# Four transposes ahead of the last attention's second products, and the layer norm's scaled copy ahead of the division

### What is the reference?

```python
x = _layernorm(x + attn(x))                 # 16 heads of 16, window 128, prefix 16
x = _layernorm(x + xattn(x, ctx_1024))      # one head of 256, causal
# third part, here called x:
for e in range(4):                          # token groups of 64, with 256, 128, 64, 32 features
    xn = _layernorm(x[:, e*64:(e+1)*64], norm_w, norm_b)
    m = 256 // 2**e
    q, k, v = (xn[..., :m] @ w[:, :m].T + b for w, b in ((q_w, q_b), (k_w, k_b), (v_w, v_b)))
attn_out = softmax(q @ k.T / 16) @ v        # 8 heads of 32
# each group: out = attn_out[:, sl, :m] @ o_w[:m, :m].T + o_b[:m], padded, plus x
x = _layernorm(x + out)
```

### What was edited?

On TensorE the four transposes Z move ahead of the second half of C3_products, which now follows the third score tile and Z. On VectorE the four operations that write XN move ahead of divide3. No instruction is added or removed.

```diff
@@ vector engine
-                if on("C", t):
-                    divide3(c)
                 if on("C1", t):
                     dve.wait_ge(proj3, 4 * c1 + 1)
                     for rows, k, t0, t1 in NESTED:
                         nc.vector.tensor_scalar(XN[0:rows, k, t0:t1], bank_of("Z")[0:rows, k * S + t0:k * S + t1],
                                                 B3[0:rows, 0, k:k + 1], B3[0:rows, 1, k:k + 1],
                                                 ALU.mult, ALU.add).then_inc(xn_ready, 1)
+                if on("C", t):
+                    divide3(c)
@@ tensor engine
                 scores(0, 0)
                 scores(0, 1)
-                if on("C", t):
-                    C3_products(t, 1)
                 scores(0, 2)
                 if on("C1", t):
                     Z(t)
+                if on("C", t):
+                    C3_products(t, 1)
                 scores(1, 0)
```

### What does the profiler show before the change?

One profiled execution on the slowest core, in us unless ns is written; L12 is line 12 of the kernel. 1 busy time (PEld: TensorE's weight loads), 2 busy tenths in 40 slices (PEclk: granted clock), 3 DMA queues, 4 the chain that ended last, 5 costly groups with the idle time before them and its releaser, 6 DMA issues.

```text
span 751.9 us, 18018 instructions
## 1 busy us (share of the span) xinstructions
PE 667.4 (89%) x6177; PEld 493.8 (66%) x6192; DVE 487.9 (65%) x1802; ACT 349.4 (46%) x753; POOL 254.9 (34%) x444
## 2 busy tenths in 40 slices
PE   3285799999999999999999999999999999989664
PEld 3153577777776777677776777677777776657453
DVE  4254557686866687676867676777778586754432
ACT  2041444546363636445463646355554636354221
POOL 4040243434252433334342524324343425233010
PEclk9598999999999999999999999999999999999675
DMA  6945645437291826355372918264554627100000
GB/s 177 193 64 77 109 62 97 87 75 96 64 121 43 120 61 103 53 94 88 75 93 63 119 42 123 43 109 62 102 80 80 91 67 104 43 2 16 1 15 14
DMA packets 94510, 58.82 MB, mean 78 GB/s; under 512 B 5296, under 2 KB 89968, under 8 KB 94448
## 3 DMA queue, kind: packets, MB, share of 16 engines
q1 hardware_dynamic: 94448, 58.09, 45.1%
HBM read 41.30 MB, written 16.78 MB: 77 GB/s over the span
## 4 chain that ended last, share of the span: by engine, by line
PE 75%; DVE 12%; issue 6%; DMA 2%; ACT 2%; SPq 1%; POOL 1%; DVEq 0%; ACTq 0%; POOLq 0%
PE misc L792 10%; PE acc L792 7%; PE misc L798 7%; PE acc L992 6%; DVE rsum L689 4%; PE acc L1045 4%; PE misc L1068 4%; PE row_ps L859 4%; PE row_ps L792 3%; PE col_ps L965 3%; PE row_ps L875 2%; PE col_ps L1017 2%; DVE XN L760 2%; PE misc L924 2%; PE row_ps L854 2%
## 5 line engine op out<-in xcount | busy, mean ns | idle before, releaser
L392 POOL TENSOR_TENSOR parts<-rest,parts 128x512 bf16<-128x512 f32 x32 | 44.2, 1382 | 177.7 <-ACT parts L446 177.7
L656 DVE CUSTOM_DVE_ANT_0 unused<-row_ps,CST 128x256 f32<-128x256 f32 x256 | 92.5, 420 | 7.6 <-issue 7.2
L399 POOL TENSOR_TENSOR rstd<-vare,minus_half 128x2 f32<-128x2 f32 (+1 forms) x48 | 38.9, 810 | 160.7 <-DVE nmean L583 107.8
L384 POOL TENSOR_SCALAR_AFFINE_SELECT PT<-PT 128x512 f32<-128x512 f32 x128 | 82.1, 641 | 0.0
L689 DVE RECIPROCAL rsum<-acc 128x128 f32<-128x128 f32 (+1 forms) x64 | 36.9, 615 | 62.3 <-PE acc L992 62.3
L530 ACT ACTIVATE PT<-col_ps 128x512 f32<-128x512 f32 x128 | 69.3, 596 | 15.7 <-PE col_ps L1019 15.0
L792 PE MATMUL acc<-XT,W 128*128 128x256 f32 x256 | 71.4, 397 | 5.3 <-DMA XT<-in_xT 5.3
L646 DVE TENSOR_REDUCE nmax<-row_ps 128x4 f32<-128x512 f32 x64 | 43.4, 678 | 42.9 <-PE row_ps L854 31.9
L792 PEld LDWEIGHTS acc<-XT,W 128*128 128x128 f32 x256 | 47.0, 198 | 15.0 <-DMA W<-in_w_qkvT 5.3
L859 PE MATMUL row_ps<-K,Q 96*128 96x256 bf16 x256 | 49.6, 276 | 1.3 <-DVE nmax L656 0.9
L1017 PE MATMUL col_ps<-Q,K 128*128 128x256 bf16 x256 | 47.4, 277 | 3.0 <-DVE Q L641 0.7
(11 more groups left out here) (147 smaller groups left out, 1750.0 us busy)
## 6 DMA issues: line engine op xcount, KB each, us to landing
parts_dram<-parts SPq DMA_DIRECT2D x32, 384.0 KB, 4.0
Q<-parts_dram SPq DMA_DIRECT2D x96, 128.0 KB, 4.8
K<-parts_dram SPq DMA_DIRECT2D x96, 128.0 KB, 4.6
XT<-in_xT SPq DMA_DIRECT2D x16, 256.0 KB, 5.8
XR<-in_x SPq DMA_DIRECT2D x16, 256.0 KB, 2.8
CT<-in_ctxT SPq DMA_DIRECT2D x16, 256.0 KB, 3.3
out<-OUT SPq DMA_DIRECT2D x16, 256.0 KB, 3.1
W<-in_w_qkvT SPq DMA_DIRECT2D x1, 512.0 KB, 3.7
```

Source lines behind the costliest of these rows:

```text
L384: nc.gpsimd.affine_select(p, p, [[0, 4], [1, P]], ALU.is_ge, fill_zero, base=0, channel_multiplier=-1).then_inc(select1, 1)
L392: nc.gpsimd.tensor_tensor(parts[:, i, 2, :, :].rearrange("p m t -> p (m t)"), rest[:, i, :], parts[:, i, 1, :, :].rearrange("p m t -> p (m ...
L656: last = nc.vector.tensor_tensor_reduce(unused[:, h, :], row_ps[:, j % 2, u * S:u * S + S], mask_last[:], -1.0, 3.0e38, ALU.add, ALU.min, ...
```

### How fast was the old version?

| quantity | value |
|---|---|
| time, median of 3 | 752.87 us (750.25 to 757.09) |
| the profiled execution's own time | 753.63 us |
| its span in the profile | 751.9 us |
| TensorE busy (PE) | 667.4 us, 89% |
| VectorE busy (DVE) | 487.9 us, 65% |
| ScalarE busy (ACT) | 349.4 us, 46% |
| GpSimd busy (POOL) | 254.9 us, 34% |
| chain that ended last | PE 75%, DVE 12%, issue 6% |

### What was expected?

TensorE, busy in nearly all of a step, was taken to set the time. Fourteen steps at 0.6 us (8.4), less about half a us in the last, gave 752.87 + 8 = 760.9 us, range 755.0 to 765.0.

### Did it help?

Change in run time: +0.89%.

The changed kernel takes 757.97 us (median of 5 runs, 756.34 to 758.95) against 751.18 us before. The ratio is 1.0089, with a 95% interval from 1.0046 to 1.0131: a loss, clear of the noise, of a little under 1%. The profiled execution took 758.95 us, its span is 757.2 us, 5.3 us more than the span before.

The account below looks back on a forecast made before the run.

Parts of the forecast that it names:

- C4's wait for XN, the scaled copy of Z, goes: TensorE ahead of C4: the 0.38 us idle goes, as XN, copied before the division, hides under the second products.
- TensorE waits some 0.6 us at Z: TensorE after the third score tile: reaches Z at about 379.05, but ScalarE ends Z2 at 379.64.
- Each step becomes about 0.6 us longer: Second products end near 381.4, not 380.1; C4 starts near 385.0, not 384.39; no later TensorE idle time recovers it.
- Fourteen such steps: Fourteen steps hold all three stages, each about 0.6 us longer: 14 x 0.6 = 8.4 us.
- The last step with Z and the division, which has no first attention, gains half a us: Last step with Z and C3: gains about half a us, as XN ran behind the division while TensorE stood still.
- slower by over 1% as the likeliest case: Whole kernel: chance 0.51 for slower by over 1%, 0.44 for within 1%, 0.05 for faster by over 1%.

### Why was the prediction right, and where its sizes were off?

The main cause of the measured loss is a new wait of TensorE: Z, the four transposes of the normalized tile Z2, was moved to where this input is not yet written. In a step of the loop TensorE is through the third score tile about 0.7 us before ScalarE ends Z2, idles 0.64 us there, and the second products of the last attention, VectorE's division, the first attention's products and C4 (the products with the output weights) all follow later. With the same two new orders but an input that was always there, the kernel took 748.66 us instead of 757.97 us, and a step 40.48 us instead of 41.34 us.

- *C4's wait for XN, the scaled copy of Z, goes, as XN hides under the second products.* It held: C4's 0.38 us of idle time ahead of it in a loop step are gone from the trace, and XN ends within 0.1 us of the division's start.
- *TensorE waits some 0.6 us at Z.* It held in the loop: 0.64 us of idle time, ended by ScalarE's Z2. From start to start Z comes 0.80 us later behind the score tile than it does without a wait (1.03 us against 0.23), so the idle time that the row shows is 0.16 us less than what the wait costs: the score tile's row lasts 0.39 us, and where nothing holds Z it starts 0.23 us after the tile's start, inside that row. The Trainium skill (Perfetto Trace Analysis, Tensor Engine Instruction) says that the end of a TensorE instruction in the profile is computed, not observed; no run here shows how far such an end lies from the true one.
- *Each step becomes about 0.6 us longer, through the first attention's products and C4, and nothing later has idle time on TensorE to take that back.* The chain was right and its size a little small: C4 came 0.83 us later in the step than before, and a first step of a pass of the two-step loop grew by 0.79 us. That nothing takes it back failed between passes: there TensorE waits for VectorE's row maxima (line 646), and this wait shrank from 5.1 to 4.3 us over its four times, 0.2 us each. The second step of a pass, counted from reciprocal to reciprocal, holds it and grew by only 0.56 us on average.
- *Fourteen such steps.* This term failed. Four of the fourteen are written out instead of looped, and the three of them that can be compared (3 and 14 at a granted clock of 1.00, 15 at 0.98 before and 0.99 after) did not grow: 41.16 to 41.13, 41.24 to 41.23 and 40.07 to 40.09 us. There Z2 is nearly in time: in step 14 it ended at 593.14 and Z started at 593.19, 0.36 us behind the start of the score tile instead of 1.03. Counted from the start of the last attention's first products, Z2 ends 2.18 us after it in step 14 and 2.77 us in the loop. Of these 0.59 us, 0.43 come from TensorE, which starts those products 2.91 us after VectorE's reciprocal of the sums instead of 2.48: ahead of the second attention's products it idles 0.30 us, which it does not in the loop, and they start 0.57 us instead of 0.15 us after the start of the matmuls before them. The other 0.16 lie between that reciprocal and Z2's end, where VectorE idles 0.29 us in the loop and not in step 14. The kernel before already shows the same 2.18 and 2.77 us, so this could have been read; one step of the loop had been read for all. Why these two idle times differ between looped and written-out steps is open. The sum from step 3 to step 16 is thus 5 x 0.79 + 4 x 0.56 + 0.76 = 7.0 us, and not 8.4.
- *The last step with Z and the division, which has no first attention, gains half a us.* It went that way: from the scores of the second half of the keys to C4 10.78 us before and 10.04 after, with XN off the chain and the division on it. TensorE's mean clock stood at half speed for parts of both stretches, so the size proves little.
- *The time, 760.9 us, and slower by over 1% as the likeliest case.* The time came out at 757.97 us, inside the range of 755 to 765, but the loss of 0.89% lies just inside 1%, so the likeliest case did not come. That the time is so near owes something to luck, as two errors worked against each other: four steps too many at 0.6 us are 2.4 us too much, and ten steps at 0.7 us instead of 0.6 are 1.0 us too little. The forecast lies 2.9 us above the time, and 1.7 us of that is the starting point, 752.87 us then and 751.18 us as the median of five. The rest cannot be split by step, as the medians differ by 6.8 us and the two profiled spans by 5.3. From step 16 on the profiled run of the changed kernel was 2.2 us shorter than the one before, and TensorE's mean clock over its last 48 us was 0.69 against 0.63 over the last 52 before. In the five profiled runs this last stretch took from 86.1 to 90.7 us; whether the change has a part in it is open.

Neither move alone would have done better. Z's move alone took 770.96 us, as the late division then pushes XN behind it, ahead of C4. XN's move alone took 771.44 us, as VectorE then stands until the late Z is done, and TensorE waits 1.6 us a step for the division.

### What carries over to other kernels?

Before an instruction is moved ahead on a busy engine, read when its input is ready in that step and when the engine would arrive. Here a wait of 0.38 us in each loop step became one of 0.45 us at another place, and with the moved instruction's input always there a step was only 0.07 us shorter than before; the 0.64 us of waiting for that input had little to be set against. Two moves on two engines can each lose alone and still belong together, so their prices can't be added. And read one step of each kind, looped and written out, before a step's difference is multiplied.

### What did the runs show of the hardware that was not expected?

A short gap on TensorE can cost more than itself. With only VectorE's order changed TensorE idled about 1.6 us at one place in each of 14 steps, and in four of those steps the granted clock fell from 1.00 to 0.50 behind the gap, that is from 2.4 to 1.2 GHz. A step of 41.61 us became one of 43.21 us. Other steps of the same run with the same gap of 1.58 us kept the full clock, so the gap alone does not decide it. That it has a part in the fall is argued and not shown by a run made for it: no loop step of the other four kernels, whose longest gap there is 1.47 us, showed a fall. The run with only TensorE's order changed, whose loop step has three gaps of 0.64, 0.45 and 0.52 us, showed the full clock all through the loop. The Trainium skill (TensorE: Matmul & The Clock Gate, What's actually happening) describes these two levels, the lower one as the state of an idle engine; the trace agrees with the two levels, at 0.50 and 1.00, though in the window at 0.50 TensorE was busy for all of its 2.00 us.
